# One C product in four moves from VectorE to GpSimd in a state-space stage

### What is the reference?

```python
dbc = u @ w_xp
dt = jax.nn.softplus(dbc[:, :DT_RANK] @ w_dt + b_dt)
B = dbc[:, DT_RANK:DT_RANK + D_STATE]
C = dbc[:, DT_RANK + D_STATE:]
A = -jnp.exp(A_log)
dA = jnp.exp(dt[:, :, None] * A[None])
dBu = dt[:, :, None] * B[:, None, :] * u[:, :, None]

def step(hst, inp):
    dAt, dBut, Ct = inp
    hst = dAt * hst + dBut
    return (hst, hst @ Ct)
_, ys = lax.scan(step, jnp.zeros((D_INNER, D_STATE), h.dtype), (dA, dBu, C))
```

### What does the change do?

In units 1, 5, 9, ... 29 of each chunk the product with C is made by GpSimd, after the bx of the fourth unit behind it. The row of C comes by a broadcast load of 256 KB into a ring of two, from a DRAM buffer that now holds the rows of B and C. VectorE's product and TensorE's spread are left out in these units; the two PSUM banks and the semaphore that counts VectorE's products go by the remaining 24 units.

```diff
-        self.b_rows = nc.dram_tensor("b_rows", (2, ST * W), FP32, kind="Internal").ap()
+        self.bc_rows = nc.dram_tensor("bc_rows", (2, 2 * ST * W), FP32, kind="Internal").ap()
...
+POOL_AT = tuple(range(1, UN, 4))
+POOL_LAG = 4
+NPOOL, ND = len(POOL_AT), UN - len(POOL_AT)
...
+def pool_units(u):
+
+    return NPOOL * (u // UN) + sum(v < u % UN for v in POOL_AT)
+
+
+def vector_units(u):
+
+    return u - pool_units(u)
+
+
+V0, P0 = -vector_units(-RG), -pool_units(-RG)
...
-                sp.dma_start(m.b_rows[q:q + 1, :].rearrange("a (s w) -> (a s) w", w=W),
-                             bc[ST:2 * ST, :]).then_inc(b_out, 16)
+                sp.dma_start(m.bc_rows[q:q + 1, :].rearrange("a (s w) -> (a s) w", w=W),
+                             bc[0:2 * ST, :]).then_inc(b_out, 16)
...
+                    if u in POOL_AT:
+                        at = POOL_AT.index(u)
+                        sp.wait_ge(pool_p, c * NPOOL + (at + P0 - 1))
+                        sp.dma_start(cbc[:, at % 2, :],
+                                     m.bc_rows[q:q + 1, n * W:(n + 1) * W].rearrange("a w -> (a w)")
+                                     .partition_broadcast(P)).then_inc(cbc_in[at % 2], 16)
...
+            def product(c, u):
+                at = POOL_AT.index(u)
+                pool.wait_ge(cbc_in[at % 2], (c * (NPOOL // 2) + (at // 2 + 1)) * 16)
+                pool.wait_ge(p_used, c * UN + (u + 1))
+                pool.wait_ge(scan_done, c * UN + (u + 9))
+                pool.tensor_tensor(ps[:, u % RG, :], hs[:, u % RG, :], cbc[:, at % 2, :], ALU.mult).then_inc(pool_p, 1)
...
                     pool.tensor_tensor(bx[:, u % RG, :], dtu[:, q, u // ST, :], bbc[:, u % 4, :], ALU.mult).then_inc(bx_ready, 1)
+                    if u - POOL_LAG in POOL_AT:
+                        product(c, u - POOL_LAG)
+                    if has_back(c) and u + UN - POOL_LAG in POOL_AT:
+                        product(c - 1, u + UN - POOL_LAG)
                     if u == 4:
                         dt_half(c, q, 1)
...
-                dve.wait_ge(p_ready, c * UN + (u + 1))
+                if (u - RG) % UN in POOL_AT:
+                    dve.wait_ge(pool_p, c * NPOOL + (pool_units(u - RG + 1) + P0))
+                else:
+                    dve.wait_ge(p_ready, c * ND + (vector_units(u - RG + 1) + V0))
...
-                    if u:
+                    if u and u - 1 not in POOL_AT:
                         times_c(c, u - 1)
...
+                at, n = vector_units(u), u % ST
+                pe.wait_ge(p_ready, c * ND + (at + V0 - 1))
+                pe.matmul(c_bank[at % 2], pick[:, n * P:(n + 1) * P], c_parts[:, q, :],
                           start=True, stop=True).then_inc(c_ready, 1)
...
-                pe.wait_ge(p_ready, c * UN + (u + 9))
+                if u in POOL_AT:
+                    pe.wait_ge(pool_p, c * NPOOL + (pool_units(u + 1) + P0))
+                else:
+                    pe.wait_ge(p_ready, c * ND + (vector_units(u + 1) + V0))
...
-                    spread_c(c, q, u)
+                    if u not in POOL_AT:
+                        spread_c(c, q, u)
```

More of the change, by code:

```diff
@@ L596, in mixer @@
         g_sq, dev, inv = soft[:, 0, :], lin[:, 0, :], soft[:, 1, :]
-        bbc = sb("bbc", [P, 4, W])
+        bbc, cbc = sb("bbc", [P, 4, W]), sb("cbc", [P, 2, W])
         bx, hs = sb("bx", [P, RG, W]), sb("hs", [P, RG, W])
@@ L617, in mixer @@
         a_ready, bx_ready, c_ready, scan_done = sem("a_ready"), sem("bx_ready"), sem("c_ready"), sem("scan_done")
+        pool_p, cbc_in = sem("pool_p"), [sem(f"cbc_in{k}") for k in range(2)]
         p_ready, p_used, state_saved, y_read, gated = sem("p_ready"), sem("p_used"), sem("state_saved"), sem("y_read"), sem("gated")
@@ L672, in body @@
                     sp.dma_start(bbc[:, u % 4, :],
-                                 m.b_rows[q:q + 1, n * W:(n + 1) * W].rearrange("a w -> (a w)")
+                                 m.bc_rows[q:q + 1, (ST + n) * W:(ST + n + 1) * W].rearrange("a w -> (a w)")
                                  .partition_broadcast(P)).then_inc(bbc_in[u % 4], 16)
+                    if u in POOL_AT:
[4 more added lines that the diff above has]
+                                     .partition_broadcast(P)).then_inc(cbc_in[at % 2], 16)
                     if fused and has_agg(c) and u % 4 == 2:
@@ L699, in _ @@
             pool.sem_inc(bx_ready, 8)
+            pool.sem_inc(pool_p, P0)
             pool.memset(mean_w[:, :], 1.0 / D).then_inc(zeroed, 1)
@@ L739, in _ @@
             chunks(pool, body)
+            for u in range(UN - POOL_LAG, UN):
+                if u in POOL_AT:
+                    product(NB - 1, u)
         @block.scalar
@@ L893, in _ @@
             dve.sem_inc(state_saved, UN // 4)
-            dve.sem_inc(p_ready, 8)
+            dve.sem_inc(p_ready, V0)
             dve.sem_inc(y_read, 1)
@@ L911, in times_c @@
             def times_c(c, u):
-                dve.wait_ge(c_ready, c * UN + (u + 1))
+                at = vector_units(u)
+                dve.wait_ge(c_ready, c * ND + (at + 1))
                 dve.wait_ge(p_used, c * UN + (u + 1))
                 dve.wait_ge(scan_done, c * UN + (u + 9))
-                dve.tensor_tensor(ps[:, u % RG, :], hs[:, u % RG, :], c_bank[u % 2], ALU.mult).then_inc(p_ready, 1)
+                dve.tensor_tensor(ps[:, u % RG, :], hs[:, u % RG, :], c_bank[at % 2], ALU.mult).then_inc(p_ready, 1)
             def gate(c, q, h):
@@ L1067, in spread_c @@
                     pe.wait_ge(c_step, 3 * c + 3)
-                pe.wait_ge(p_ready, c * UN + (u + 7))
-                n = u % ST
-                pe.matmul(c_bank[u % 2], pick[:, n * P:(n + 1) * P], c_parts[:, q, :],
+                at, n = vector_units(u), u % ST
+                pe.wait_ge(p_ready, c * ND + (at + V0 - 1))
+                pe.matmul(c_bank[at % 2], pick[:, n * P:(n + 1) * P], c_parts[:, q, :],
                           start=True, stop=True).then_inc(c_ready, 1)
```

### What does the profiler show before the change?

How to read it: one execution, slowest core, us unless ns; L and a number is a source line. 1 busy time by engine, 2 the same in 40 slices (tenths; PEclk the granted TensorE clock), 3 DMA queues, 4 the chain that set the end, 5 groups by cost and what they waited for, 6 DMA issues and landing times. The chain is left out here.

```text
span 1612.0 us, 20965 instructions
## 1 busy us (share of the span) xinstructions
PE 1152.4 (71%) x5636; PEld 651.7 (40%) x5636; DVE 1228.0 (76%) x2036; ACT 776.1 (48%) x1205; POOL 595.0 (37%) x450
## 2 busy tenths in 40 slices
PE   1355555455538898989899989999887733089995
PEld 0233434334323333434344434343333332078884
DVE  4899999999973479898989898888999856712332
ACT  4755455455425645556464646464654242213333
POOL 0012121112230567475757566665758223300000
PEclk9988788888888999999999999999999966589998
DMA  6588888888833445444535354544335100055551
GB/s 212 212 329 328 317 318 325 319 323 321 324 133 90 138 154 172 131 159 124 174 118 182 117 171 128 164 144 132 116 107 155 43 3 1 0 173 163 165 167 52
DMA packets 97665, 278.21 MB, mean 173 GB/s; under 512 B 11896, under 2 KB 12544, under 8 KB 84640
## 3 DMA queue, kind: packets, MB, share of 16 engines
q1 hardware_dynamic: 81760, 248.69, 46.3%
q10 hardware_dynamic: 15840, 28.84, 4.7%
HBM read 248.32 MB, written 29.16 MB: 172 GB/s over the span
## 5 line engine op out<-in xcount | busy, mean ns | idle before, releaser
L728 POOL TENSOR_TENSOR bx_fast<-dtu_fast,bbc_fast 128x512 f32<-128x512 f32 x320 | 410.4, 1294 | 181.5 <-DVE hs_fast L908 176.5
L908 DVE TENSOR_TENSOR_SCAN hs_fast<-ps,state_fast,bx_fast 128x512 f32<-128x512 f32 x320 | 407.0, 1275 | 8.5 <-POOL bx_fast L728 4.3
L351 PE MATMUL ps<-h_halves,masked 128*128 128x257 f16 x1600 | 218.0, 297 | 216.9 <-DVE masked L293 216.8
L1078 PE MATMUL ps<-agg,ident 128*128 128x512 f32 x640 | 335.0, 607 | 1.4 <-DVE yg_fast L923 1.4
L872 ACT ACTIVATE ps<-dts_fast,decay_fast 128x512 f32<-128x512 f32 x320 | 217.6, 688 | 242.5 <-DVE hs_fast L908 239.6
L351 PEld LDWEIGHTS ps<-h_halves,masked 128*128 128x128 fp8e4 x1600 | 162.9, 105 | 272.3 <-issue 240.3
L258 ACT ACTIVATE sign_out<-adj 128x2048 bf16<-128x2048 uint32 x100 | 191.0, 1910 | 143.8 <-DVE bits L303 143.1
L915 DVE TENSOR_TENSOR agg<-hs_fast,ps 128x512 f32<-128x512 f32 x320 | 212.7, 665 | 28.7 <-PE ps L1070 27.7
L471 PE MATMUL ps<-h_halves,bits_l 128*128 128x257 f16 x1600 | 179.0, 275 | 66.7 <-DMA bits_l<-adj_compact 66.7
L1011 PE MATMUL ps<-bits_fast,h_halves 128*128 128x512 fp8e4 x800 | 206.9, 382 | 24.6 <-DVE h_halves L152 24.6
L471 PEld LDWEIGHTS ps<-h_halves,bits_l 128*128 128x128 fp8e4 x1600 | 157.0, 98 | 88.8 <-issue 67.0
(11 more groups left out here) (268 smaller groups left out, 1094.3 us busy)
## 6 DMA issues: line engine op xcount, KB each, us to landing
adj<-in_adj SPq DMA_DIRECT2D x100, 1024.0 KB, 7.0
bbc_fast<-b_rows SPq DMA_DIRECT2D x320, 256.0 KB, 3.4
adj_compact<-bits ACTq DMA_DIRECT2D x100, 256.0 KB, 6.0
bits_fast<-adj_compact SPq DMA_DIRECT2D x80, 320.0 KB, 3.9
bits_l<-adj_compact SPq DMA_DIRECT2D x40, 640.0 KB, 4.1
x_cur<-in_x SPq DMA_DIRECT2D x1, 2560.0 KB, 10.6
h_block<-in_L_gnn_h SPq DMA_DIRECT2D x10, 256.0 KB, 7.1
out<-x_cur ACTq DMA_DIRECT2D x10, 256.0 KB, 2.3
```

Of the source, the lines that this page charges most:

```text
L351: mm = pe.matmul(m.acc[it // 2][:, it % 2, 0:HW], masked[:, k % MR, at:at + P], m.hh[:, k * CH + j, 0:HW], start=(k + j == 0), stop=(k == ...
L728: pool.tensor_tensor(bx[:, u % RG, :], dtu[:, q, u // ST, :], bbc[:, u % 4, :], ALU.mult).then_inc(bx_ready, 1)
L908: dve.tensor_tensor_scan(hs[:, u % RG, :], da_bank[u % 3], bx[:, u % RG, :], state[:, u:u + 1], ALU.mult, ALU.add).then_inc(scan_done, 1)
L1078: pe.matmul(y_bank, m.ident[:, :], ps[:, u % RG, :], start=(n == 0), stop=(n == ST - 1)).then_inc(p_used, 1)
```

### What were the times without the change?

| | before |
|---|---|
| median of 3 runs | 1614.74 us (1610.75 to 1615.56) |
| the profiled execution | 1613.67 us, span 1612.0 us |
| TensorE busy over the span | 1152.4 us |
| VectorE busy over the span | 1228.0 us |
| ScalarE busy over the span | 776.1 us |
| GpSimd busy over the span | 595.0 us |

### What did the forecast say?

VectorE and TensorE pace each other; after the change TensorE's busy 67 us a chunk is the floor. With its remaining waits a chunk takes 71 instead of 75 us, ten chunks give back about 40 us: 1576 us, range 1550 to 1606.

### Faster or slower?

| | before | after |
|---|---|---|
| median | 1613.47 us (4 runs, 1610.75 to 1615.56) | 1590.38 us (4 runs, 1589.99 to 1590.58) |
| span of the profiled execution | 1612.0 us | 1586.5 us |
| VectorE busy over the span | 1228.0 us | 1192.9 us |
| TensorE busy over the span | 1152.4 us | 1135.4 us |
| GpSimd busy over the span | 595.0 us | 692.6 us |

The account below looks back on a forecast made before the run.

Parts of the forecast that it names:

- 4 us off each of ten chunks: State-space stage: a chunk of 32 units takes 71 us instead of 75; ten chunks give back about 40 us.
- the stated range: Whole kernel: 1550 to 1606 us around the predicted 1576 us; chance of faster 0.82.
- a charge of 2 us a chunk: VectorE's normalization: may wait for GpSimd's input as GpSimd's lead falls from eight units to about four; 2 us a chunk.
- eight products of 0.665 us: VectorE in the state-space stage: eight products with C removed, on the path, 5.3 us a chunk.
- eight spreads of 0.39 us: TensorE in the state-space stage: eight spreads removed, on the path, 3.1 us a chunk.
- the forecast's floor: TensorE's busy time in a chunk becomes 67 us instead of 70, the least a chunk can take.
- VectorE's wait at its gates: Units 5 and 21 lose their spread, so part of the wait for TensorE should go, 1 to 2 us a chunk.
- GpSimd's products cost 1.3 us each: GpSimd in the state-space stage: eight products like its bx, 10.4 us a chunk; 47 us becomes 58 of about 70.
- the 71 that were forecast: Chunk time in the state-space stage: TensorE's 67 us floor with its remaining waits, 71 us instead of 75.
- The way to the other side: GpSimd's eight products in series with scans: each chunk pays 10.4 us for 5.3 saved, 1666 us; chance of slower 0.11.

### Why was the prediction right in its direction and too high in the gain?

The forecast was 1576 us, 38 us faster; the kernel took 1590.38 us, 23 us faster than 1613.47. **The gain comes mostly from the eight C products a chunk that VectorE no longer does, and nearly half of it is lost again because GpSimd, now busier and in longer unbroken pieces, holds up VectorE's operations that read both inputs from SBUF.** With GpSimd's products and loads left out and everything else as changed, the kernel took 1567.97 us: 46 us of gain, of which GpSimd's part takes back 22. Of these 22, 17.4 us are such operations: over the state-space stage they sum to 68.0 us in the changed kernel and to 50.6 us without GpSimd's part. With the changed kernel's work, but GpSimd held still for a moment at VectorE's gates (where it multiplies y with z) and at the first two of three subtractions that split C into parts, the kernel took 1574.59 us, and the operations 50.0 us.

The forecast took 4 us off each of ten chunks. In the profiled executions the five in the middle, called the loop or the five chunks below, gave 2.5 each, the last three 3.6 and the first two 1.0. That the time still lies in the stated range is partly luck: a cost was missing from the sum, savings were set too high, and a charge of 2 us a chunk was hardly paid.

Point by point:

- *VectorE is spared eight products of 0.665 us, 5.3 us a chunk, and they lie on the path.* Right on the path, and a little too large. A row overlaps with the next one, so its price is from start to start, as in this timeline of the kernel before:

```profile
1010.16 0.66 DVE L915 TENSOR_TENSOR agg<-hs_fast,ps 128x512 f32<-128x512 f32 x1
1010.74 1.28 DVE L908 TENSOR_TENSOR_SCAN hs_fast<-ps,state_fast,bx_fast 128x512 f32<-128x512 f32 x1
```

  That is 0.58 us, so 4.6 us for eight. Without GpSimd's part a chunk in the loop did fall by 4.74 us, from 75.84 to 71.10. That isn't the price of the products alone: the spreads were gone too, and 0.6 us of it is two-input operations that also got shorter.

- *TensorE is spared eight spreads of 0.39 us, 3.1 us a chunk, on the path.* This term was mis-sized. TensorE's rows overlap even more; in the kernel before, where the spread's row is 0.38 us, the next matmul starts 0.22 us behind the spread:

```profile
1008.11 0.38 PE L1070 MATMUL ps<-c_parts_fast,pick_fast 96*128 96x512 bf16 x1
...
1008.33 0.81 PE L1011 MATMUL ps<-bits_fast,h_halves 128*128 128x512 fp8e4 x3
```

  That bounds eight spreads at 1.8 us a chunk, and only where TensorE has no gap. With the eight spreads made again and read by nobody, a chunk of the changed kernel took 73.88 us instead of 73.34: 0.5 us net, and an estimated 0.8 to 0.9 us without the meetings (told below) that got shorter in that run. TensorE's busy time fell from 70.3 to 68.8 us a chunk, not to the 67 of the forecast's floor.

  The Trainium skill, "TensorE: Matmul & The Clock Gate", section "Back-to-back issue gap", gives an isolated matmul of 512 columns at the full clock a gap of about 216 ns, and one in a sustained stream about 131 ns. Here, in a stream at a granted clock of 1.00, the trace shows 0.22 us, which agrees with the first figure and not with the second.

- *VectorE's wait at its gates shrinks by 1 to 2 us a chunk, since units 5 and 21 lose their spread.* This did not happen: 23.0 us in five chunks before, 22.6 after. VectorE got there earlier by about as much as TensorE did.

- *GpSimd's products cost 1.3 us each, it comes to 58 us of about 70 a chunk, and its smaller lead costs VectorE 2 us a chunk at the normalization.* The time and the load are right (1.27 us; 57.9 us of 73.3). The cost is in another place. In the loop VectorE does not wait for GpSimd at the normalization at all; only in the first chunk did that wait grow, from 1.7 to 4.0 us. What VectorE pays stands mostly inside its own rows, not in front of them: of the 11.2 us by which GpSimd's part lengthened five chunks, 9.1 are VectorE's busy time.

- *What the forecast left out* is that GpSimd's work costs VectorE time without any wait between them, where the two meet. Of VectorE's operations, those with two SBUF inputs summed to 29.7 us in five chunks before and 35.8 after (the gate's multiply 0.83 to 1.37 us, two subtractions on 32 partitions 0.68 to 1.28 and 1.67 us; others got shorter), while those with an input in PSUM kept their time to about 1%. The kernel before had such meetings too, in other places (the normalization took 1.39 us there and 0.68 after). The rows for this were at hand: two subtractions of the same form took 0.68 us and a third 1.53 us, in one chunk. Holding GpSimd still brought the sum to 24.9 us and a chunk from 73.34 to 70.50 us, about the 71 that were forecast. That agreement is luck in part: the kernel so held has fewer meetings than the kernel before, 24.9 against 29.7 us or 1 us a chunk, and the forecast's errors on the spreads, the gates and the normalization offset each other.

  The Trainium skill, "SBUF — State Buffer", section "Who interferes with whom", says that a VectorE instruction with two SBUF inputs contends with a GpSimd instruction that reads SBUF, that the contention is an exclusive lock, and that issue order decides who blocks. The trace agrees: a subtraction that started 0.54 us into a GpSimd product of 1.28 us lasted 1.29 us instead of 0.68, and ended 0.55 us after the product.

- *The way to the other side: GpSimd loses its lead and its products stand in series with the scans, 1666 us.* It did not come to that. GpSimd kept a lead: its product still waits for VectorE's scan, 51.9 us in five chunks.

What stays open: 7 us between the kernel with GpSimd held still (1574.59) and the one without its products (1567.97). In the profiled executions it is 4.9 us: 1.6 ahead of the stage, 2.6 in its first two chunks, 3.2 in the last three, 0.5 behind the stage, less the 3.0 by which the five chunks in the loop are shorter with GpSimd held still. Over the stage VectorE is busy for 608 us in both, so the difference there lies in its waits. Its wait at the normalization of the first chunk (4.0 us against 2.9) and one of 2.0 us in a late chunk are part of it; the rest was not followed.

### What carries over to other kernels?

Moving work to GpSimd cost VectorE more than the waits show, since VectorE has operations with both inputs in SBUF. In another kernel that has such operations, look for one form of instruction with two durations in the rows, and price each meeting (here 0.5 to 1 us). Where GpSimd has time to spare, a wait that holds it still over those operations can return most of that price (16 of 22 us here). Price a removed instruction from its start to the next one's start in a full stretch, not by its row: 0.58 for 0.665 us on VectorE and 0.22 for 0.39 us on TensorE here.

### What did the runs show that was not expected?

Three more waits made a kernel faster by 16 us (1590.38 to 1574.59), although they only delay an engine. And GpSimd's eight products left a chunk in the loop no longer than it is without them (70.50 and 71.10 us), once they were kept away from three places in VectorE's order; GpSimd's own bx shortened from 1339 to 1277 ns with that, so both sides pay for a meeting.
